# A masked adjacency product: h0 loaded in two unequal transfers, the matrix laid out in memory by chunks

**Trace summary.** One profiled execution on the slowest core, in us unless ns is written; L12 is line 12 of the kernel. 1 busy time (PEld: TensorE's weight loads), 2 busy tenths in 40 slices (PEclk: granted clock), 3 DMA queues, 4 the chain that ended last, 5 costly groups with the idle time before them and its releaser, 6 DMA issues.

```text
span 281.1 us, 10028 instructions
## 1 busy us (share of the span) xinstructions
PE 238.6 (85%) x4553; PEld 229.2 (82%) x4553; DVE 250.1 (89%) x244; ACT 229.2 (82%) x217; POOL 196.5 (70%) x100
## 2 busy tenths in 40 slices
PE   4162899989998968979999699999887999998891
PEld 1072899979997968979999699989887999988791
DVE  4989999999997899899877599999798999997985
ACT  5693899989975768788696499998998996987890
POOL 1186899999996765599999786366166894745440
PEclk9757599999999997999999989999979999999996
DMA  7999999999999999999999999999999999999702
GB/s 239 422 401 398 421 419 416 420 354 419 418 417 416 419 418 418 417 417 420 418 414 423 419 415 416 418 417 417 413 401 415 411 414 417 412 413 412 295 31 93
DMA packets 18281, 109.30 MB, mean 389 GB/s; under 512 B 1320, under 2 KB 1400, under 8 KB 18240
## 3 DMA queue, kind: packets, MB, share of 16 engines
q1 hardware_dynamic: 17248, 103.97, 90.7%
q10 hardware_dynamic: 576, 2.62, 2.3%
q0 software_dynamic: 416, 2.09, 1.9%
HBM read 105.93 MB, written 2.62 MB: 386 GB/s over the span
## 4 chain that ended last, share of the span: by engine, by line
DMA 45%; PE 22%; DVE 15%; POOL 8%; issue 7%; ACT 1%; SPq 1%; DVEq 0%; POOLq 0%; ACTq 0%
DMA a_ring<-adj_t 40%; PE ps L499 9%; DVE m_ring L655 9%; PE ps L501 9%; POOL neg L355 7%; DMA x_sb<-x 6%; PE ps L533 3%; DVE stats L623 2%; ACT junk L437 1%; DVE out_sb L700 1%; DVE out_sb L694 1%; POOL h_sb L326 0%; PE ps L523 0%; DVE recip L687 0%; SPq L270 0%
## 5 line engine op out<-in xcount | busy, mean ns | idle before, releaser
L655 DVE SCALAR_TENSOR_TENSOR m_ring<-ps,label_col,a_ring 128x1920 bf16<-128x1920 uint8 (+3 forms) x118 | 221.4, 1933 | 19.8 <-DMA a_ring<-adj_t 18.0
L499 PE MATMUL ps<-h_sb,m_ring 128*128 128x129 f16 x1560 | 197.1, 224 | 30.5 <-DVE m_ring L655 17.2
L437 ACT ACTIVATE junk<-a_ring 128x3840 uint8<-128x3840 uint16 (+5 forms) x60 | 174.2, 2912 | 32.2 <-DMA a_ring<-adj_t 32.2
L501 PE MATMUL ps<-h_sb,m_ring 128*128 128x128 f16 x1560 | 196.8, 226 | 0.0
L355 POOL TENSOR_SCALAR neg<-a_ring 128x3840 bf16<-128x3840 f32 (+2 forms) x50 | 148.9, 2987 | 59.8 <-DMA a_ring<-adj_t 59.7
L499 PEld LDWEIGHTS ps<-h_sb,m_ring 128*128 128x128 bf16 x1560 | 156.4, 101 | 35.6 <-DVE m_ring L655 23.0
L501 PEld LDWEIGHTS ps<-h_sb,m_ring 128*128 128x128 bf16 x1560 | 155.0, 99 | 0.0
L533 PE MATMUL ps<-h_sb,neg 128*128 128x1 f16 x1340 | 40.6, 163 | 2.3 <-POOL neg L355 2.3
L533 PEld LDWEIGHTS ps<-h_sb,neg 128*128 128x128 bf16 x1340 | 38.5, 96 | 3.3 <-POOL neg L355 3.0
L446 ACT ACTIVATE junk<-a_ring 128x3600 uint8<-128x3600 f32 (+4 forms) x10 | 24.4, 2444 | 0.0
L413 ACT ACTIVATE h_full<-x_sb,shift,rstd 128x128 f32<-128x128 f32 x40 | 15.8, 480 | 2.6 <-DVE shift L644 2.6
(11 more groups left out here) (69 smaller groups left out, 58.9 us busy)
## 6 DMA issues: line engine op xcount, KB each, us to landing
a_ring<-adj_t SPq DMA_DIRECT2D x19, 1920.0 KB, 17.4
a_ring<-adj_t SPq DMA_DIRECT2D x19, 1800.0 KB, 18.5
a_ring<-adj_t SPq DMA_DIRECT2D x19, 1280.0 KB, 17.9
x_sb<-x SPq DMA_DIRECT2D x4, 640.0 KB, 16.0
h_full<-h ACTq DMA_DIRECT2D x4, 640.0 KB, 9.6
result<-out_sb POOLq DMA_DIRECT2D x2, 960.0 KB, 10.8
a_ring<-adj_t SPq DMA_DIRECT2D x1, 960.0 KB, 18.2
a_ring<-adj_t SPq DMA_DIRECT2D x1, 900.0 KB, 15.8
```

The costliest lines, as they stand in the source:

```text
L437: nc.scalar.activation(junk[k % 2][:, 0:nb * w].rearrange("p (b i) -> p b i", i=w), a_of(q).bitcast(U16)[:, :, 0:2 * w:2], ACT.Copy, accum ...
L499: nc.tensor.matmul(acc(k, 0, W1), m, h_sb[:, b, 0:W1], start=(b == 0 and k % PER_BANK == 0), stop=False, skip_group_check=True)
L501: mm = nc.tensor.matmul(acc(k, 0, F), m, h_sb[:, b, W1:W], start=False, stop=(b == NB - 1), skip_group_check=True)
L655: nc.vector.scalar_tensor_tensor(m_ring[:, at % MR, i:i + w], label_row[g][:, i:i + w], label_col[:, b:b + 1], a_of(q)[:, b % 2, i:i + w], ...
```

**Timings so far.**

| what | before |
|---|---|
| time, median of 3 runs | 282.96 us |
| time of the profiled execution | 282.9 us |
| its span | 281.1 us |
| busy: TensorE, VectorE, ScalarE, GpSimd | 85%, 89%, 82%, 70% of the span |
| moved by DMA | 109.30 MB, mean 389 GB/s |
| chain of work that ended last | DMA 45%, TensorE 22%, VectorE 15%, GpSimd 8% |

**Reference program.**

```python
def _L0_gnn_ref(input, A, h0, y):
    adj = A * (y @ y.T)                      # keep pairs of one class
    row_l1 = jnp.maximum(jnp.sum(jnp.abs(adj), axis=1, keepdims=True), EPS)
    support = (adj / row_l1) @ input
    return (1.0 - AL) * support + AL * h0
h = jnp.maximum(_layernorm(x, axis=-1), 0.0)
x = x + _L0_gnn_ref(h, adj, L0_gnn_h0, L0_gnn_y)
```

**Modification.** The host lays each column group out by chunks: for each chunk and partition the rows of its two blocks lie side by side, so a chunk's load reads one contiguous row per partition instead of two rows that lie apart. The bytes in the ring are the same. (The rows of the second group are padded in memory to 3,648 elements; the padding isn't loaded.) Each of the four h0 loads becomes two, of partitions 0 to 99 and 100 to 127.

```diff
+    H0_ROWS = 100
...
+        adj_of = (adj_a, adj_b, adj_c)
...
-                j, i = bs[0] * P, FIRST[g] * P
-                sp.dma_start(a_of(q), adj_t[j:j + len(bs) * P, i:i + w].rearrange("(b p) i -> p b i", p=P),
-                             ).then_inc(a_loaded[g][c % SLOTS[g]], 16)
+                at, end = region(q)
+                sp.dma_start(a_ring[:, at:end], adj_of[g][c, :, 0:end - at]).then_inc(a_loaded[g][c % SLOTS[g]], 16)
...
-                pool.wait_ge(h0_loaded[n % 2], 16 * (n // 2 + 1))
+                pool.wait_ge(h0_loaded[n % 2], 32 * (n // 2 + 1))
...
-                act.dma_start(h_full[:, n % 2, :, :], h0[:, n * PART:(n + 1) * PART, :]).then_inc(h0_loaded[n % 2], 16)
+                for rows in (slice(0, H0_ROWS), slice(H0_ROWS, P)):
+                    act.dma_start(h_full[rows, n % 2, :, :], h0[rows, n * PART:(n + 1) * PART, :]).then_inc(h0_loaded[n % 2], 16)
...
+    def in_chunks(g):
+        at, end = columns_of(g, n, p)
+        w = end - at
+        chunks = np.zeros((-(-full // (2 * p)), p, -(-2 * w // 64) * 64), adj.dtype)
+        for b in range(full // p):
+            chunks[b // 2, :, b % 2 * w:(b % 2 + 1) * w] = adj_t[b * p:(b + 1) * p, at:end]
+        return chunks
```

More of the change, by code:

```diff
@@ L19, in label_tiles_of, with build_masked_adjacency @@
     return [(g, i - at, min(LABEL_TILE, end - i)) for g, (at, end) in enumerate(ends) for i in range(at, end, LABEL_TILE)]
-def build_masked_adjacency(nc, x, adj_t, rem, h0, y, y_t, y_tiles, out, *, N):
+def build_masked_adjacency(nc, x, adj_t, rem, h0, y, y_t, y_tiles, adj_a, adj_b, adj_c, out, *, N):
     F32, BF16, F16 = mybir.dt.float32, mybir.dt.bfloat16, mybir.dt.float16
@@ L262, in _ @@
                 q = place[g, c]
-                bs, w, before = blocks_of(c), WIDTH[g], held_by(q)
+                before = held_by(q)
                 if before is not None:
@@ L803 @@
         "y_tiles": y_tiles,
+        "adj_a": in_chunks(0),
+        "adj_b": in_chunks(1),
+        "adj_c": in_chunks(2),
     }
```

**Forecast.** The prediction took the kernel to be bound by its DMA loads from 63 us on: 282.96 - 2.9 + 3.1 = 283.2, taken as 282.9 us because some engines may have been lighter before; 8 in 10 within 280.4 to 285.8.

**Effect.** Slower: a run takes 4.7% more time than it did.

| | before | changed |
|---|---|---|
| time, median of 4 runs each | 282.93 us | 296.36 us |
| ratio, 95% interval | | 1.0474 (1.0449 to 1.0499) |
| span of the profiled execution | 281.1 us | 294.9 us |
| moved by DMA | 109.30 MB, 389 GB/s | 109.30 MB, 371 GB/s |
| chain that ended last: DMA | 45% | 55% |

The change costs 13.4 us; the predicted time was 282.9 us, and 296.36 us lies outside the range. First the windows of the changed kernel that answer to the earlier trace rows (us of the stretch, busy time of each engine, granted clock, DMA share, GB/s).

The account below looks back on a forecast made before the run.

Parts of the forecast that it names:

- a fixed 6 to 10 ns a row: In the DMA queue: part of each row's time that doesn't depend on its length, estimated from long and short rows' rates.
- 2.9 us for halving the rows: Chunk loads after 63 us: 8 fewer rows an engine per chunk over some 49 chunks, 2.4 to 3.9 us, counted 2.9.
- the last column group gain little: Last column group: can take little of the saving, as TensorE was busy 20.55 of 21 us at 231 to 252 us.
- How the rows of h0 are spread: The h0 loads: 100 partitions to 10 engines, 28 to 14, so ten engines get 12 rows, where all had 8.
- What is saved before 63 us: Start of the kernel: the queue had to wait (354 GB/s, VectorE and GpSimd without a gap), so savings are mostly lost.
- 4 more of 5,120 B at 26 GB/s, 0.79 us a load, 3.1 us for four: The four h0 loads: extra rows on ten engines can't be caught up, as every chunk waits for its slowest engine; 3.1 us.
- The slower case: Whole kernel: no fixed part per row, uneven h0 loads cost all of 3.1 us, ending at 286.1 us; chance of slower 0.37.

**Why the prediction was wrong.**

The main cause of the 13.4 us: while an h0 transfer over a part of the partitions is in flight, the DMA packets, those of the matrix too, take some 1.4 times as long. Matrix rows of 15,360 B took a median of 782 ns beside the first h0 load of the changed kernel and 579 ns beside the same load in one transfer of 128 partitions. The rate fell from about 425 to between 307 and 319 GB/s in four stretches of 11 to 14 us, 13.7 us of lost time by those rates, in a kernel that waits for its loads. With h0 back in one transfer and the new layout kept the kernel took 278.84 us; with the split alone in the old layout it took 298.01 us, against 282.75 us before.

- The layout. The prediction took a fixed 6 to 10 ns a row from the rates of long and short rows, and counted 2.9 us for halving the rows. This held: undisturbed rows of 7,680 B most often took 291 ns and those of 15,360 B 573 ns, 9 ns less than two short ones, and the layout alone saved 3.9 us. It was 1.0 us too careful. It had let the last column group gain little because TensorE was nearly full there; by its windows from 189 to 252 us that group ran at 419 GB/s with the layout alone and 413 before, so it did gain.
- How the rows of h0 are spread. That 100 partitions go to 10 engines and 28 to 14 fits: h0's queue shows 24 completions a load, and the packets of the first load, joined end to end in time, form 16 strings, of which ten hold about 12 h0 rows (eight hold 12, one 10, one 14), four hold 2 and two none.
- What is saved before 63 us. The prediction took most of it to be lost, which wasn't tested by a run of its own. With the layout alone the rate up to 63 us was 392 GB/s, against 388 before, worth some 0.6 us at 425 GB/s; so a part of it was kept.
- The step that failed: "4 more of 5,120 B at 26 GB/s, 0.79 us a load, 3.1 us for four". It priced the split by the count of rows on the fullest engine, with each row at the speed that rows had before, and put what h0 does to the matrix rows beside it at nothing. Measured on the new layout, the split cost 17.5 us. With h0 in 96 and 32 partitions, where each of 16 engines has 8 rows as before, the kernel still took 288.8 us, 10.0 us over the layout alone. The row's speed was not a constant: an h0 row of 5,120 B took a median of 266 ns in the first load of the changed kernel, against 200 ns before.
- The bound on the slow side. The slower case, 286.1 us, summed the same terms with the layout's gain at nothing, so it couldn't hold a loss that isn't a count of rows.

What decides is which partitions a transfer covers. In two transfers of all 128 partitions, five blocks each, the kernel took 279.16 us and matrix rows 578 ns; with one transfer of partitions 0 to 95 alone, on 16 engines with 6 rows each, it took 283.48 us and matrix rows 820 ns, though it moved less. So neither a second transfer nor an uneven count is needed, and none of three cuts by partitions (100 and 28, 96 and 32, 120 and 8) escaped. It isn't the whole condition: of the 20 loads over a part of the partitions in five kernels, 18 ran at 273 to 324 GB/s, and two, the fourth with 96 alone and the fourth with 96 and 32, at 383 and 352.

Why that slows the packets is argued, not shown: the records name no engine and no port, and no run tells the writing into SBUF, the memory on the chip, from the reading of h0. The likely reading is that in a transfer of 128 partitions every engine writes a set of partitions of its own, and that in one of 96, 100 or 120 the engines write into each other's sets. By this reading these sets can't be 16 plain blocks of 8, as I had assumed when I forecast at most 2 us for the cut into 120 and 8: with 120 partitions on 15 engines, 8 rows each, the matrix rows slowed from the first h0 rows on, and the cut cost 12.2 us. The Trainium skill, "DMA: Bandwidth & Descriptors", section "The descriptor swizzle", says just this of a transfer of 128 partitions: each engine writes four partitions and the four that lie 32 above, all on one port of SBUF. The runs fit it, in that beside h0 transfers of all 128 partitions the rate was 423 to 430 GB/s in the new layout, and beside the others 273 to 383; the sets themselves no run here shows. By the Trainium skill, "SBUF — State Buffer", section "Door 1: The DMA port swizzle", the rate depends on how many of the 16 ports the partitions reach, and by its table partitions 0 to 95 reach all 16. So the number of ports alone would not slow the transfer of 96 partitions, beside which matrix rows took 820 ns; no record here shows a port.

The count of rows may keep a part. Lost rate in the four loads, against 425 GB/s, gives 13.7 us of the 17.5 us (100 and 28, four rows more on ten engines), (124 x 10 + 119 x 10 + 116 x 8 + 112 x 10) / 425 = 10.5 of 12.2 us (120 and 8, one row more on some engines; its 23 completions a load are 15 + 8) and (120 x 10 + 118 x 9 + 128 x 8 + 73 x 9) / 425 = 9.3 of 10.0 us (96 and 32, even). What is left over, 3.8, 1.7 and 0.7 us (the rates are those of one execution, the costs differences of medians), grows with the unevenness as the 3.1 us of the prediction would, but no run isolates it.

**What to carry to other kernels.**

Beside a stream that loads all 128 partitions at full rate, cut a transfer along the free dimension, not along the partitions: here two halves by blocks cost 0.3 us, and a cut by partitions 10 to 17.5 us. A DMA share near 1.0 said nothing of the rate here (1.01 in the stretches at 307 GB/s and in those at 426); where the rate drops at full share, compare the time of single packets of one size inside and outside the drop. Before a transfer is priced by its bytes or rows, ask whether it still covers all 128 partitions: here the price of one that did not fell on everything else in flight.

**What was unexpected of the hardware.**

The slow-down isn't confined to engines that carry h0. Set end to end in time, the packets of the changed kernel from 94 to 110 us fall into 16 strings, and in two of them, without any h0 row, the matrix rows beside the load still took 688 to 1,073 ns, against 573 ns undisturbed. (The strings are an estimate, worked out from starts and durations so that the gaps are smallest; the records don't name the engine.) And h0 is only some 0.66 MB of the 4.3 MB that moved in the first hole (307 GB/s x 14 us), 15% of the bytes, yet it took more than a quarter of the rate.
